# A gated graph network's first aggregate: left halves of four adjacency rows first, weights turned between the last two half aggregates

## Chip, cores and metric

One core of a Trainium2 chip runs the whole program. The metric is device microseconds of one execution; lower is better. Engines are named as in the profile: PE is TensorE, DVE VectorE, ACT ScalarE, POOL GpSimd, SP SyncE.

## What is computed

Three steps of a gated graph update on eight samples of 1024 nodes with 256 features, with one 1024 by 1024 matrix `adj`, given as both the in and the out matrix; then a residual and a layer norm:

```python
h = x
for _ in range(3):
    a_in = einsum('nm,bmd->bnd', adj, h)
    a_out = a_in
    av = concatenate([a_in, a_out], -1)
    z = sigmoid(lin(av, w3_w, w3_b) + lin(h, u3_w, u3_b))
    r = sigmoid(lin(av, w4_w, w4_b) + lin(h, u3_w, u3_b))
    hv = tanh(lin(av, w5_w, w5_b) + lin(r * h, u5_w, u5_b))
    h = (1 - z) * h + z * hv
out = layernorm(x + h)
```

## The kernel before

Every matrix product is made of three products of the type fp32r: an operand is split into a part "hi" (a copy by ACT, rounded to fp32r) and a part "lo" (by DVE: the operand less its hi), and hi·hi, lo·hi and hi·lo are added up in PSUM. Steps of samples are turns (`turn(p, pos)`), 24 in all, written for each engine as a queue of its own; semaphores alone order the engines against each other, and each engine takes its queue strictly as written. From the second turn on, the product with `adj` is made with seven block products (a Strassen scheme), which needs sums of the quarters of `adj`, called S1 to S4.

The beginning, which the change touches, makes the first turn's operands and its aggregate `A = adj · x`:

- SP loads the eight rows of tiles of `adj` (128 x 1024 each, 512 KB), the first four ahead of the two halves of x (512 KB each), then five weights, then moves blocks of x (`exchange_to_features`).
- PE turns each row tile with eight transposes of 128 x 128 (`adj_turn`, L704 to L713) into PSUM: slots 0 to 3 for the first four rows, slots 2 and 3 by turns for the others.
- ACT copies each half row out of PSUM as hi (`adj_hi`), DVE makes lo (`adj_lo`, through `lo`, L1298), and ACT later copies the whole value to `adjT` (`adj_whole`); row 0's whole value is an addition on DVE (`row0_whole`).
- ACT and DVE split x into hi and lo, four node tiles (128 x 1024) at a time (`first_nodes_hi`, `first_nodes_lo`).
- PE adds up A with `half_A(c, h, ks)` (L683 to L696): chunk c of the output nodes, which are columns of PSUM slot c; half h of them, which comes from row tiles 0 to 3 (h = 0) or 4 to 7 (h = 1); and the node tiles ks as the sum's index. Tiles 0 to 3 of that index lie in the left halves of the adjacency rows. One tile is six matmuls of 256 columns.
- `wake_clock(n)` (L698 to L702) turns the identity n times into slot 0; nobody reads it.
- The weights are added (DVE, L1301, L1304), turned by PE (`weight_turn`, L715 to L722) in slots 2 and 3, and split by ACT and DVE (`weight_hi`, `weight_lo`, L1374 to L1381). `u5` and the biases follow in a second piece (`weights_last`).
- After that PE makes r of the first turn (`do_first_R`, L794 to L802): 12 matmuls of 512 columns with `w4` and the aggregate, and 12 with `u3` and h, for each chunk in slot 2 + c.

DVE's queue after the adjacency is: the sums of weights, S1, the lo parts of u3, w4, dz, w5, S3, the lo parts of chunk 0 of A (`agg`), lo of u5, the biases, S2 and S4 (two subtractions of 128 x 2048, named `adjT`), lo of h's chunk 0 (`h_lo(0)`, `node_tiles<-hT`), lo of A's chunk 1, `h_lo(1)`, and lo of S3 (`adj_ops<-adjT`). POOL works once in the second turn, on sums of the weight dz (`sums_of_dz`, L583 to L607), from the time DVE has two of its lo parts (`D_lo`).

## Time and profile before

| | |
|---|---|
| median of 3 runs | 1128.78 us (1128.29 to 1129.38) |
| the profiled execution | 1128.55 us |
| its span, first to last instruction | 1126.8 us |
| PE busy | 1104.4 us, 98% of the span |
| weight loads of PE | 916.8 us, 81% |
| DVE busy | 952.7 us, 85% |
| ACT busy | 629.2 us, 56% |
| POOL busy | 82.0 us, 7% |
| mean granted clock of PE | 0.993 |
| PE's longest waits | 4.3 us for POOL, once; 3.7 us for DVE at the end, in two |

The span is 1.75 us shorter than the execution's time; both belong to the same execution. A time in a row counts from the span's start. A row of the timeline merges equal instructions (x24: 24 of them), and in square brackets stands the idle time of the engine before it and who ended it. The start of the next row says more of a duration than the row's own, since the end of one instruction overlaps the start of the next by up to some two tenths of a microsecond.

### The profile page before, as it was taken

Reading aid. Unit: us, or ns where it says so; the run is one execution under the profiler, and the core shown is the slowest. Engines: PE = TensorE matmul, PEld = TensorE weight load, DVE = VectorE, ACT = ScalarE, POOL = GpSimd, SP = SyncE. Lnnn points to the kernel's source line nnn. Section 1 sums busy time; section 2 is a strip of 40 time slices with the busy share of each in tenths; the row PEclk is TensorE's granted clock in tenths of the full one; section 3 lists DMA queues with packets and bytes.
Section 4 is the critical chain, followed back from the end, with each engine's and each line's share of the span. In section 5 each row is a group of like instructions: output and inputs, shape, how many; then the busy total and the mean of one; then the engine's idle time right before and its main releaser. Section 6 shows DMA issues by size and latency. Waiting matters only on the chain.

```text
span 1126.8 us, 14504 instructions
## 1 busy us (share of the span) xinstructions
PE 1104.4 (98%) x5001; PEld 916.8 (81%) x5001; DVE 952.7 (85%) x1308; ACT 629.2 (56%) x1051; POOL 82.0 (7%) x111
## 2 busy tenths in 40 slices
PE   9998999999999999999999999999999999999995
PEld 8986888888788888888878888888878888888884
DVE  6997888888768889898787888988977789889877
ACT  6654575664444756656434566566544465665732
POOL 1002000000303000000031100000021300000004
PEclk9998999999999999999999999999999999999998
DMA  9573646637566565275754852744756647446552
GB/s 302 203 260 114 186 150 187 184 120 219 198 215 215 167 198 179 94 248 190 203 175 145 280 176 91 248 152 119 245 166 197 219 165 243 152 128 191 178 155 75
DMA packets 114365, 206.53 MB, mean 183 GB/s; under 512 B 10214, under 2 KB 28144, under 8 KB 113648
## 3 DMA queue, kind: packets, MB, share of 16 engines
q1 hardware_dynamic: 111376, 195.86, 54.7%
q0 software_dynamic: 2640, 9.44, 2.3%
q8 instruction: 40, 0.66, 0.2%
q14 instruction: 37, 0.30, 0.1%
q10 hardware_dynamic: 272, 0.26, 0.1%
HBM read 156.77 MB, written 16.25 MB: 154 GB/s over the span
## 4 chain that ended last, share of the span: by engine, by line
PE 90%; DVE 7%; issue 1%; ACT 1%; POOL 1%; DMA 1%; SPq 0%; POOLq 0%; DVEq 0%; ACTq 0%
PE slot L638 37%; PE slot L655 20%; PE slot L628 12%; PE slot L669 7%; PE slot L827 6%; PE slot L905 4%; PE slot L694 2%; DVE stats L1446 1%; DVE node_tiles L1298 1%; DVE x_res L1301 1%; DMA h_nodes<-in_adj_dram 1%; DVE agg L1298 1%; DVE adj_ops L1298 0%; DVE adj_sums L1298 0%; PE slot L710 0%
## 5 line engine op out<-in xcount | busy, mean ns | idle before, releaser
L638 PE MATMUL slot<-adj_ops,node_tiles 128*128 128x512 f32 x1380 | 320.6, 389 | 0.0
L638 PEld LDWEIGHTS slot<-adj_ops,node_tiles 128*128 128x128 f32 x1380 | 259.0, 188 | 54.1 <-DVE held L1301 0.4
L638 PE MATMUL slot<-adj_sums,node_tiles 128*128 128x512 f32 x552 | 128.9, 389 | 0.0
L638 PEld LDWEIGHTS slot<-adj_sums,node_tiles 128*128 128x128 f32 x552 | 103.6, 188 | 21.5
L957 ACT ACTIVATE node_tiles<-held 128x512 fp32r<-128x512 f32 x92 | 55.9, 627 | 70.9 <-PE slot L638 36.7
L957 ACT ACTIVATE held<-slot 128x512 f32<-128x512 f32 x69 | 41.3, 599 | 82.1 <-DVE node_tiles L1298 47.3
L669 PE MATMUL slot<-node_tiles,u3T_hi 128*128 128x512 f32 x256 | 86.7, 390 | 0.1
L1050 ACT ACTIVATE rbuf<-slot,bias 128x512 f32<-128x512 f32 x96 | 61.0, 686 | 45.6 <-PE slot L827 27.8
L827 PE MATMUL slot<-agg,u5T_hi 128*128 128x512 f32 x240 | 78.5, 391 | 1.9 <-DVE agg L1298 1.9
L655 PE MATMUL slot<-adj_ops,weight_sums 128*128 128x512 f32 x288 | 79.4, 394 | 0.2 <-DVE adj_ops L1298 0.2
L563 POOL TENSOR_TENSOR rstd<-var_eps,minus_half 128x8 f32<-128x8 f32 (+1 forms) x8 | 13.9, 1733 | 879.9 <-DVE var_eps L1465 879.9
L1599 DVE TENSOR_TENSOR rbuf<-rbuf,hT 128x1024 f32<-128x1024 f32 x48 | 58.6, 1221 | 22.7 <-ACT rbuf L1029 19.8
L1298 DVE TENSOR_TENSOR agg<-rbuf,agg 128x512 fp32r<-128x512 f32 x92 | 59.3, 686 | 18.1 <-ACT agg L957 18.1
L957 ACT ACTIVATE node_tiles<-hT 128x1024 fp32r<-128x1024 f32 x48 | 50.8, 1057 | 41.8 <-PE slot L638 37.0
L957 ACT ACTIVATE adj_ops<-adj_whole 128x512 fp32r<-128x512 f32 x64 | 38.6, 626 | 46.9 <-DVE adj_whole L1304 46.9
L655 PEld LDWEIGHTS slot<-adj_ops,weight_sums 128*128 128x128 f32 x288 | 54.8, 191 | 12.0 <-issue 0.5
L1298 DVE TENSOR_TENSOR node_tiles<-held,node_tiles 128x512 fp32r<-128x512 f32 x92 | 63.3, 696 | 1.4 <-ACT node_tiles L957 1.4
L957 ACT ACTIVATE agg<-rbuf 128x512 fp32r<-128x512 f32 x92 | 52.9, 624 | 19.6 <-PE slot L628 19.6
L1325 DVE STREAM_TRANSPOSE rbuf<-hT 128x1024 f32<-128x1024 f32 x46 | 57.2, 1243 | 5.6 <-issue 3.5
L1304 DVE TENSOR_TENSOR rbuf<-rbuf,hT 128x1024 f32<-128x1024 f32 (+1 forms) x48 | 57.4, 1195 | 5.3 <-ACT rbuf L1050 4.9
L1398 DVE TENSOR_TENSOR rbuf<-rbuf,slot 128x1024 f32<-128x1024 f32 x46 | 56.2, 1222 | 4.8
L1301 DVE TENSOR_TENSOR hT<-hT,rbuf 128x1024 f32<-128x1024 f32 x46 | 58.0, 1262 | 1.6
(190 smaller groups left out, 2257.8 us busy)
## 6 DMA issues: line engine op xcount, KB each, us to landing
adj_ops<-saved_A SPq DMA_DIRECT2D x45, 2048.0 KB, 9.8
adj_ops<-saved_S SPq DMA_DIRECT2D x32, 1024.0 KB, 6.1
h_nodes<-rbuf SPq DMA_DIRECT2D x368, 64.0 KB, 5.2
x_in<-in_x_dram SPq DMA_DIRECT2D x7, 1024.0 KB, 7.7
hT<-x_res SPq DMA_DIRECT2D x112, 64.0 KB, 2.0
x_res<-in_x_dram SPq DMA_DIRECT2D x7, 1024.0 KB, 5.7
out_dram<-x_res POOLq DMA_DIRECT2D x7, 1024.0 KB, 10.2
saved_A<-adj_ops SPq DMA_DIRECT2D x2, 2048.0 KB, 14.8
```

Of the source, the lines that this page charges most:

```text
L628: last = nc.tensor.matmul(ps[:, a, :], s, m, start=opens and n == 0, stop=closes and n == len(todo) - 1, skip_group_check=continues)
L638: last = nc.tensor.matmul(ps, node[:, low, cols], mov[:, k, :], start=not adds and k == n == 0, stop=k == KC - 1 and n == 2, skip_group_ch ...
L655: last = nc.tensor.matmul(ps, stationary(low), moving_[mov], start=opens and n == 0, stop=n == 2, skip_group_check=True)
L669: last = nc.tensor.matmul(ps, w_["u3"][:, k, a * P:(a + 1) * P], moving(c, low)[:, k, :], start=opens and k == n == 0, stop=k == DT - 1 an ...
L827: last_ = nc.tensor.matmul(ps[:, a, :], s["u5"][:, k, a * P:(a + 1) * P], agg[:, c, low, k, :], start=False, stop=k == DT - 1 and n == 2, ...
L957: return nc.scalar.activation(dst, src, ACT.Copy)
L1050: return nc.scalar.activation(gates(c)[:, a, :], slot[c][:, a, :], ACT.Tanh, bias=bias[:, 2, a:a + 1])
L1298: return nc.vector.tensor_tensor(dst, src, hi.bitcast(F32), ALU.subtract)
L1301: return nc.vector.tensor_tensor(dst, one, other, ALU.add)
L1304: return nc.vector.tensor_tensor(dst, one, other, ALU.subtract)
L1325: nc.vector.transpose(by_blocks(gates(c).rearrange("p r n -> p (r n)")), by_blocks(hT[i][:, 2 * c:2 * c + 2, :, :].rearrange("p r a n -> p ...
L1599: nc.vector.tensor_tensor(like_h(gates(c)), like_h(gates(c)), chunk(i, c), ALU.mult).then_inc(s_rh, 1)
```

## The change

The rows of `adj` are turned in half rows ("units" of 512 columns, one PSUM bank each, in slots 2 and 3 alone). The left halves of rows 0 to 3 and the first four tiles of x are loaded first, and PE adds them into both chunks, with the four right halves turned in between. `row0_whole` is gone; ACT copies all whole values. The weights are turned one half aggregate later, and `u5` with the biases after the last one. The second `wake_clock` has no wait of its own.

```diff
+            x_0 = nat(x, 0)
             for j in range(KC):
-                load_adj(j)
-            x_0 = nat(x, 0)
+                sp.dma_start(adj_row[j][:, 0:CH], adj[j * P:(j + 1) * P, 0:CH]).then_inc(s_adj[j], DMA)
             sp.dma_start(x_in[:, 0:KC, :], x_0[:, 0:KC, :]).then_inc(s_x_half, DMA)
+            for j in range(KC):
+                sp.dma_start(adj_row[j][:, CH:N], adj[j * P:(j + 1) * P, CH:N]).then_inc(s_adj_right[j], DMA)
             sp.dma_start(x_in[:, KC:KT, :], x_0[:, KC:KT, :]).then_inc(s_xin, DMA)
...
+            def adj_turn(j, h):
+                pe.wait_ge(s_adj_right[j] if j < KC and h else s_adj[j], DMA)
+                if unit(j, h) >= 4:
+                    pe.wait_ge(s_adj_f, unit(j, h) - 3)
+                for k in range(KC):
+                    turned_ = nc.tensor.transpose(turned_in(j, h)[:, k * P:(k + 1) * P],
+                                                  adj_row[j][:, (h * KC + k) * P:(h * KC + k + 1) * P], ident[:])
+                turned_.then_inc(s_adjT, 1)
...
             for j in range(KC):
-                adj_turn(j)
-            pe.wait_ge(s_adj_lo, 2)
+                adj_turn(j, 0)
             wake_clock(26)
...
             def weights_last():
-                pe.wait_ge(s_w_lo, 1)
+                pe.wait_ge(s_w_lo, 2)
                 pe.wait_ge(s_b, 5 * DMA)
...
             def first_aggregate():
+                pe.wait_ge(s_adj_lo, KC)
+                for h in range(2):
+                    pe.wait_ge(s_nat_lo, h + 1)
+                    half_A(0, 0, range(2 * h, 2 * h + 2))
+                for j in range(KC):
+                    adj_turn(j, 1)
+                half_A(1, 0, range(KC))
+                for j in (KC, KC + 1):
+                    for h in range(2):
+                        adj_turn(j, h)
                 pe.wait_ge(s_adj_lo, 2 * KC)
-                pe.wait_ge(s_nat_lo, 1)
-                half_A(0, 0, range(KC))
-                adj_turn(4)
-                adj_turn(5)
-                pe.wait_ge(s_nat_lo, 2)
+                pe.wait_ge(s_nat_lo, 3)
                 half_A(0, 0, range(KC, KT))
-                adj_turn(6)
-                adj_turn(7)
-                half_A(1, 0)
+                for j in (KC + 2, KC + 3):
+                    for h in range(2):
+                        adj_turn(j, h)
+                half_A(1, 0, range(KC, KT))
                 pe.wait_ge(s_adj_lo, 2 * KT)
+                half_A(0, 1).then_inc(s_A, 1)
                 weights_first()
-                half_A(0, 1).then_inc(s_A, 1)
+                half_A(1, 1).then_inc(s_A, 1)
                 weights_last()
-                half_A(1, 1).then_inc(s_A, 1)
...
                 def do_first_R(c):
-                    pe.wait_ge(s_w_lo, 3)
-                    pe.wait_ge(s_bias_in, 1)
+                    pe.wait_ge(s_w_lo, 2 + c)
+                    if c == 1:
+                        pe.wait_ge(s_bias_in, 1)
...
             for j in range(KC):
-                adj_hi(j)
-            first_nodes_hi(0, s_x_half)
-            first_nodes_hi(1, s_xin)
-            adj_whole(2)
-            adj_whole(3)
-            adj_whole(1)
-            for j in range(KC, KT):
-                adj_hi(j)
-                if j % 2:
-                    adj_whole(j - 1)
-                    adj_whole(j)
+                adj_hi(j, 0)
+            act.wait_ge(s_x_half, DMA)
+            first_nodes_hi(range(0, 2))
+            first_nodes_hi(range(2, KC))
+            for j in range(KC):
+                adj_whole(j, 0)
+            for j in range(KC):
+                adj_hi(j, 1)
+            act.wait_ge(s_xin, DMA)
+            first_nodes_hi(range(KC, KT))
+            for j in range(KC):
+                adj_whole(j, 1)
+            for j in range(KC, KT, 2):
+                for copies in (adj_hi, adj_whole):
+                    for h in range(4):
+                        copies(j + h // 2, h % 2)
...
             for j in range(KC):
-                adj_lo(j)
-            first_nodes_lo(0)
-            first_nodes_lo(1)
+                adj_lo(j, 0)
+            first_nodes_lo(1, range(0, 2))
+            first_nodes_lo(2, range(2, KC))
+            for j in range(KC):
+                adj_lo(j, 1)
+            first_nodes_lo(3, range(KC, KT))
             blocks_of_x(0, rbuf[:])
             blocks_of_x(1, rbuf[:])
             for j in range(KC, KT):
-                adj_lo(j)
-                if j == KC + 1:
-                    row0_whole()
+                for h in range(2):
+                    adj_lo(j, h)
```

Three places show how the instructions stand. The first is PE's queue from the fourth row of `adj` to the first half aggregate; `slot` is PSUM, `h_nodes` and `rbuf` hold rows of `adj`, L702 is `wake_clock`, L694 `half_A`. Before:

```order
L710 MATMUL slot<-ident,h_nodes 128x128 [waits adj_row_loaded2]
L710 MATMUL slot<-ident,h_nodes 128x128 x7
L710 MATMUL slot<-ident,h_nodes 128x128 [waits adj_row_loaded3]
L710 MATMUL slot<-ident,h_nodes 128x128 x7
L702 MATMUL slot<-ident 128x128 [waits adj_lo_ready]
L702 MATMUL slot<-ident 128x128 x25
L694 MATMUL slot<-adj_ops,node_tiles 128x2x128 [waits first_nodes_lo_ready,adj_lo_ready]
L694 MATMUL slot<-adj_ops,node_tiles 128x2x128 x23
```

And now (L721 is `adj_turn`, L714 `wake_clock`, L706 `half_A`):

```order
L721 MATMUL slot<-ident,h_nodes 128x128 [waits adj_row_loaded2]
L721 MATMUL slot<-ident,h_nodes 128x128 x3
L721 MATMUL slot<-ident,h_nodes 128x128 [waits adj_row_loaded3]
L721 MATMUL slot<-ident,h_nodes 128x128 x3
L714 MATMUL slot<-ident 128x128 x26
L706 MATMUL slot<-adj_ops,node_tiles 128x2x128 [waits first_nodes_lo_ready,adj_lo_ready]
L706 MATMUL slot<-adj_ops,node_tiles 128x2x128 x11
L706 MATMUL slot<-adj_ops,node_tiles 128x2x128 [waits first_nodes_lo_ready]
L706 MATMUL slot<-adj_ops,node_tiles 128x2x128 x11
L721 MATMUL slot<-ident,rbuf 128x128 [waits adj_kept_whole,adj_row_right_half_loaded0]
L721 MATMUL slot<-ident,rbuf 128x128 x3
L721 MATMUL slot<-ident,rbuf 128x128 [waits adj_kept_whole,adj_row_right_half_loaded1]
```

The right halves have moved behind the first 24 matmuls, and the wake-up no longer waits. The second place is PE's queue from the end of half h = 0 to the first product of r. Before (L720 is `weight_turn`):

```order
L694 MATMUL slot<-adj_ops,node_tiles 128x2x128 x48
L720 MATMUL slot<-ident,weight_rows 128x128 [waits weights_loaded,weight_halves_added,adj_kept_whole,adj_lo_ready]
L720 MATMUL slot<-ident,weight_rows 128x128 x7
L720 MATMUL slot<-ident,weight_rows 128x128 [waits dz_is_w3_minus_w4]
L720 MATMUL slot<-ident,weight_rows 128x128 x7
L694 MATMUL slot<-adj_ops,node_tiles 128x2x128 x48
L743 MATMUL slot<-ident,held 128x10 [waits biases_loaded,weights_lo_ready]
L720 MATMUL slot<-ident,held 128x128 x4
L694 MATMUL slot<-adj_ops,node_tiles 128x2x128 x48
L628 MATMUL slot<-agg,w4T_hi 128x512 [waits C00_lo_ready,C01_lo_ready,bias_transposed,weights_lo_ready]
```

And now (L730 is `weight_turn`):

```order
L706 MATMUL slot<-adj_ops,node_tiles 128x2x128 x24
L706 MATMUL slot<-adj_ops,node_tiles 128x2x128 [waits adj_lo_ready]
L706 MATMUL slot<-adj_ops,node_tiles 128x2x128 x47
L730 MATMUL slot<-ident,weight_rows 128x128 [waits weight_halves_added,weights_loaded,adj_kept_whole]
L730 MATMUL slot<-ident,weight_rows 128x128 x7
L730 MATMUL slot<-ident,weight_rows 128x128 [waits dz_is_w3_minus_w4]
L730 MATMUL slot<-ident,weight_rows 128x128 x7
L706 MATMUL slot<-adj_ops,node_tiles 128x2x128 x48
L752 MATMUL slot<-ident,held 128x10 [waits biases_loaded,weights_lo_ready]
L730 MATMUL slot<-ident,held 128x128 x4
L640 MATMUL slot<-agg,w4T_hi 128x512 [waits C01_lo_ready,C00_lo_ready,weights_lo_ready]
```

Of the two half aggregates of 48 matmuls that stood behind the 16 turned weights, one stands there now; u5 and the biases stand behind both. The third place is DVE's queue from S1 to S2 and S4. Before:

```order
L1301 TENSOR_TENSOR adjT<-adjT 128x4x512 [waits adj_row0_kept_whole,adj_kept_whole]
L1298 TENSOR_TENSOR u3T_lo<-slot,u3T_hi 128x512 [waits weights_kept_whole,weights_hi_ready]
L1298 TENSOR_TENSOR w4T_lo<-slot,w4T_hi 128x512
L1298 TENSOR_TENSOR dzT_lo<-slot,dzT_hi 128x512 [waits weights_kept_whole,weights_hi_ready]
L1298 TENSOR_TENSOR w5T_lo<-slot,w5T_hi 128x512
L1304 TENSOR_TENSOR adjT<-adjT 128x4x512 [waits adj_sums_ready]
L1298 TENSOR_TENSOR agg<-slot,agg 128x512 [waits C00_hi_ready]
L1298 TENSOR_TENSOR agg<-slot,agg 128x512 [waits C01_hi_ready]
L1298 TENSOR_TENSOR u5T_lo<-slot,u5T_hi 128x512 [waits weights_hi_ready]
L1301 TENSOR_TENSOR bias<-bias_in 128x2 [waits bias_transposed]
L1301 TENSOR_TENSOR bias<-bias_in 128x2 x2
L1304 TENSOR_TENSOR adjT<-adjT 128x4x512 [waits adj_sums_ready] x2
```

The change leaves these rows where they are against each other, each with its wait; only their line numbers and row 0's wait in the first of them go.

## Rows read from the trace of the kernel before

**Rows 1.** Timeline of PE, 0 to 42 us: start, duration, what, idle before.

```profile
5.82 1.09 PE L710 MATMUL slot<-ident,rbuf 128*128 128x128 f32 x8 [0.17 <-DMA rbuf<-in_adj_dram]
7.31 1.09 PE L710 MATMUL slot<-ident,h_nodes 128*128 128x128 f32 x8 [0.40 <-DMA h_nodes<-in_adj_dram]
...
9.58 3.00 PE L702 MATMUL slot<-ident 128*128 128x128 f32 x26
12.78 3.10 PE L694 MATMUL slot<-adj_ops,node_tiles 128*128 128x256 f32 x24 [0.20 <-DVE node_tiles L1298]
15.72 1.91 PE L710 MATMUL slot<-ident,x_res 128*128 128x128 f32 x16
17.39 3.12 PE L694 MATMUL slot<-adj_ops,node_tiles 128*128 128x256 f32 x24
...
22.01 5.99 PE L694 MATMUL slot<-adj_ops,node_tiles 128*128 128x256 f32 x48
27.84 1.93 PE L720 MATMUL slot<-ident,weight_rows 128*128 128x128 f32 x16
29.53 6.00 PE L694 MATMUL slot<-adj_ops,node_tiles 128*128 128x256 f32 x48
...
36.02 6.00 PE L694 MATMUL slot<-adj_ops,node_tiles 128*128 128x256 f32 x48
41.86 0.40 PE L628 MATMUL slot<-agg,w4T_hi 128*128 128x512 f32 x1
```

**Rows 2.** Timeline of DVE, 5 to 49 us.

```profile
5.88 2.55 DVE L1298 TENSOR_TENSOR adj_ops<-slot,adj_ops 128x512 fp32r<-128x512 f32 x4 [5.88 <-ACT adj_ops L957]
...
25.79 1.90 DVE L1301 TENSOR_TENSOR weight_rows<-weight_rows 128x512 f32<-128x512 f32 x3 [1.70 <-DMA held<-in_L_gnn_u_w_dram]
...
31.59 0.69 DVE L1298 TENSOR_TENSOR u3T_lo<-slot,u3T_hi 128x512 fp32r<-128x512 f32 x1 [0.98 <-ACT h_nodes L957]
...
36.20 1.29 DVE L1298 TENSOR_TENSOR agg<-slot,agg 128x512 fp32r<-128x512 f32 x2
...
38.21 4.61 DVE L1304 TENSOR_TENSOR adjT<-adjT 128x2048 f32<-128x2048 f32 x2
43.16 1.22 DVE L1298 TENSOR_TENSOR node_tiles<-hT,node_tiles 128x1024 fp32r<-128x1024 f32 x1 [0.33 <-ACT node_tiles L957]
...
46.87 2.29 DVE L1298 TENSOR_TENSOR adj_ops<-adjT,adj_ops 128x2048 fp32r<-128x2048 f32 x1 [0.16 <-ACT adj_ops L957]
```

**Rows 3.** Chain that ended last, 40 to 102 us: start, duration, what.

```profile
46.87 2.29 DVE adj_ops L1298
...
92.92 0.61 DVE adj_ops L1298
...
100.62 1.27 POOL dz_sums L604
```

**Rows 4.** Timeline of ACT, 5 to 65 us.

```profile
5.25 1.09 ACT L957 ACTIVATE adj_ops<-slot 128x512 fp32r<-128x512 f32 x2 [3.23 <-PE slot L710]
...
10.31 1.06 ACT L957 ACTIVATE node_tiles<-x_in 128x1024 fp32r<-128x1024 f32 x1
...
63.93 1.15 ACT L957 ACTIVATE agg<-rbuf 128x512 fp32r<-128x512 f32 x2 [0.56 <-PE slot L628]
```

**Rows 5.** Timeline of PE, 101 to 108 us and 1115 us.

```profile
101.93 2.93 PE L655 MATMUL slot<-adj_ops,dz_sums 128*128 128x512 f32 x6 [4.33 <-POOL dz_sums L604]
...
107.11 0.87 PE L655 MATMUL slot<-adj_ops,dz_sums 128*128 128x512 f32 x3
...
1115.20 0.65 PE L944 MATMUL slot<-ident,h_nodes 128*128 128x128 f32 x4 [3.03 <-DVE h_nodes L1301]
```

**Rows 6.** Windows: length, busy of PE PEld DVE ACT POOL, PEclk, DMA share, GB/s.

```profile
100.00:101.00 1.00, 0.00 (x0) 0.00 (x0) 1.00 (x3) 0.00 (x0) 0.92 (x2) 0.57 0.00 0
1115.00:1116.00 1.00, 0.65 (x4) 0.42 (x4) 0.96 (x3) 0.66 (x2) 0.20 (x1) 1.00 0.09 33
```

More of the change, by code:

```diff
@@ L176, in gnn_program @@
         s_adj = [sem(f"adj_row_loaded{j}") for j in range(KT)]
+        s_adj_right = [sem(f"adj_row_right_half_loaded{j}") for j in range(KC)]
         s_w = sem("weights_loaded")
@@ L373, in splits, with unit, turned_in, first_nodes @@
             return 0 < pos < POS - 1
-        def adj_slot(j):
-            return slot[j] if j < 4 else slot[2 + j % 2]
+        def unit(j, h):
+            return h * KC + j if j < KC else 2 * j + h
+        def turned_in(j, h):
+            b = unit(j, h) % 4
+            return slot[2 + b // 2][:, b % 2, :]
+        def first_nodes(low, ks):
+            K, k = divmod(ks[0], KC)
+            return tiles[:, 2 * K:2 * K + 2, low, :].rearrange("p a (k f) -> p k a f", k=KC)[:, k:k + len(ks)]
         def turned(j, h):
-            return wide(adj_slot(j)).rearrange("p (k r q) -> p k r q", r=Q, q=SQ)[:, h * KC:(h + 1) * KC]
+            return turned_in(j, h).rearrange("p (k r q) -> p k r q", r=Q, q=SQ)
         def first_columns(low, j, h):
@@ L472, in _ @@
             exchange_to_features(0, rbuf, 0)
[L473 removed]
+            sp.wait_ge(s_nat_lo, 3)
             load_x_in(1)
@@ L965, in normalise, with adj_hi, adj_whole, first_nodes_hi @@
                 row.then_inc(s_out, 1)
-            def adj_hi(j):
-                for h in range(2):
-                    act.wait_ge(s_adjT, 2 * j + h + 1)
-                    copy(first_columns(0, j, h), turned(j, h)).then_inc(s_adj_hi, 1)
-            def adj_whole(j):
-                for h in range(2):
-                    act.wait_ge(s_adj_lo, 2 * j + h + 1)
-                    copy(whole_columns(j, h), turned(j, h)).then_inc(s_adj_f, 1)
-            def first_nodes_hi(K, loaded):
-                act.wait_ge(loaded, DMA)
-                copy(tiles[:, 2 * K:2 * K + 2, 0, :].rearrange("p a (k f) -> p k a f", k=KC),
-                     x_in[:, K * KC:(K + 1) * KC, :].rearrange("p k (a f) -> p k a f", a=DT)).then_inc(s_nat_hi, 1)
+            def adj_hi(j, h):
+                act.wait_ge(s_adjT, unit(j, h) + 1)
+                copy(first_columns(0, j, h), turned(j, h)).then_inc(s_adj_hi, 1)
+            def adj_whole(j, h):
+                act.wait_ge(s_adj_lo, unit(j, h) + 1)
+                copy(whole_columns(j, h), turned(j, h)).then_inc(s_adj_f, 1)
+            def first_nodes_hi(ks):
+                copy(first_nodes(0, ks),
+                     x_in[:, ks[0]:ks[-1] + 1, :].rearrange("p k (a f) -> p k a f", a=DT)).then_inc(s_nat_hi, 1)
             def weight_hi(s, n, ws):
@@ L1094, in first_half @@
                         if c == 0:
-                            weight_hi(2, 3, ("u5",))
-                            copy(bias_in[:].rearrange("p b a -> p (b a)"), slot[2][:, 1, 0:5 * DT]
+                            weight_hi(3, 3, ("u5",))
+                            copy(bias_in[:].rearrange("p b a -> p (b a)"), slot[3][:, 1, 0:5 * DT]
                                  ).then_inc(s_bias_in, 1)
@@ L1304, in sub, with adj_lo @@
                 return nc.vector.tensor_tensor(dst, one, other, ALU.subtract)
-            def adj_lo(j):
-                for h in range(2):
-                    dve.wait_ge(s_adj_hi, 2 * j + h + 1)
-                    lo(first_columns(1, j, h), turned(j, h), first_columns(0, j, h)).then_inc(s_adj_lo, 1)
+            def adj_lo(j, h):
+                dve.wait_ge(s_adj_hi, unit(j, h) + 1)
+                lo(first_columns(1, j, h), turned(j, h), first_columns(0, j, h)).then_inc(s_adj_lo, 1)
             def by_blocks(t):
@@ L1327, in blocks_of_h, with first_nodes_lo @@
                                     ).then_inc(done, 1)
-            def first_nodes_lo(K):
-                dve.wait_ge(s_nat_hi, K + 1)
-                at = [tiles[:, 2 * K:2 * K + 2, low, :].rearrange("p a (k f) -> p k a f", k=KC) for low in range(2)]
-                lo(at[1], x_in[:, K * KC:(K + 1) * KC, :].rearrange("p k (a f) -> p k a f", a=DT), at[0]
-                   ).then_inc(s_nat_lo, 1)
-            def row0_whole():
-                for h in range(2):
-                    add(whole_columns(0, h), first_columns(0, 0, h).bitcast(F32), first_columns(1, 0, h).bitcast(F32)
-                        ).then_inc(s_row0_f, 1)
-            for j in range(KC):
-                adj_lo(j)
-            first_nodes_lo(0)
-            first_nodes_lo(1)
+            def first_nodes_lo(n, ks):
+                dve.wait_ge(s_nat_hi, n)
+                lo(first_nodes(1, ks), x_in[:, ks[0]:ks[-1] + 1, :].rearrange("p k (a f) -> p k a f", a=DT),
+                   first_nodes(0, ks)).then_inc(s_nat_lo, 1)
+            for j in range(KC):
+                adj_lo(j, 0)
[4 more added lines that the diff above has]
+            first_nodes_lo(3, range(KC, KT))
             blocks_of_x(0, rbuf[:])
```

23 lines of the change are left out of this document (5 added, 18 removed).

## The prediction

> **What bounds the kernel now.** I read the timeline of PE first, for what the change moves. From 12.78 us PE works without a pause: the first 24 matmuls of the aggregate, turned rows, more matmuls, the weights at 27.84, 48 matmuls at 29.53, u5 and the biases, 48 more at 36.02, and r from 41.86 on [rows 1]. Before 12.78 it waits for the loads and for DVE's parts of x, and spends 3.00 us on 26 wake-up transposes. By this view alone, an earlier start and nothing else is what counts.
>
> The timeline of DVE says something else. DVE idles up to about 31 us: 1.70 us for the weights' load, then 0.98 us, until ACT has the hi parts of the turned weights. From u3's lo part at 31.59 to S3's lo part at 46.87 it has only two pauses, 0.33 and 0.16 us [rows 2]. The chain of waits then shows which of the two counts: from 46.87 to the piece that begins at 92.92 it runs through DVE's own instructions, but for 0.61 us of ACT, and then through POOL's seven instructions on the weight sums, to the one at 100.62 [rows 3]. At 101.93 PE has waited 4.33 us for that one [rows 5]. So in the first 102 us the end is set by when DVE gets its turned weights and by the work queued behind them. PE is full beside it, and bounds the kernel only after that; what it loses or gains before 97.6 us (101.93 less 4.33) counts only as far as DVE waits for it.
>
> **Step 1, the start of the aggregate.** The left halves of four rows are 1 MB, as much as the two whole rows whose second let PE go at 5.82; with 512 KB of x it is what three whole rows were, at 7.31 [rows 1]. PE: 16 transposes take 1.67 us (15.72 to 17.39), so the last 4 end at 5.82 + 0.42 = 6.2, and the wake-up (3.00) ends at 9.2. ACT and DVE: ACT's copy of x took 1.06 us for four tiles [rows 4], so two tiles, 0.53, from 7.5 to 8.05; DVE's lo of half a row takes 2.55 / 4 = 0.64 [rows 2], four of them from 5.88 to 8.4, and then the lo of two tiles to 9.1. Both give about 9.2 in place of 12.78: 3.6 us earlier. What the wake-up cost is not gained, since it now sets this start.
>
> **Step 2, PE up to the weights.** From 12.78 to 27.84 are 15.06 us for 96 matmuls and 32 transposes. To these come the 16 transposes of the right halves, 1.67, which stood before 12.78, and 48 matmuls, 5.83 (22.01 to 27.84), which now stand ahead of the weights [rows 1]: 22.56 us. PE turns half rows as ACT empties four banks; laying ACT's copies behind one another at 0.54 each [rows 4] gives PE a wait of 0.2 at the last of the 16 units, and none elsewhere. The weights are turned at 9.2 + 22.56 + 0.2 = 32.0 in place of 27.84: **4.2 us later**. The weights' load, which DVE had at 25.79, is early enough. Bounds for the start: 9.2 at best (the wake-up's end), and 11.5 if x comes no sooner than ACT began on it before, 10.31 [rows 4], with 0.53 and 0.64 behind. I take 9.2, since loads of the same bytes set it.
>
> **Step 3, DVE behind the weights.** u3's lo part begins 3.75 us after the weights' turn (31.59 less 27.84), so at 35.75. In before's order, which is kept, 15.28 us lie between it and S3's lo part, 0.49 of them waits, which go, as ACT has less queued between: 14.8. S3's lo part begins at 50.55 in place of 46.87: **3.7 us later**. The earlier start of DVE gives nothing back: its lead turns into idle time ahead of u3's lo part. By about 26 it is through with the adjacency, as at 25.79 before, and has only the four sums of weights (1.90 for three, so 2.5) and S1 (half of the 4.61 of S2 and S4) to do [rows 2]: idle from about 31 to 35.75, nearly 5 us, an estimate. `row0_whole`, gone from DVE, lies in that idle time too. The key is that S2 and S4 (4.61 us at 38.21) and chunk 0's lo parts stood under PE's last 48 matmuls; now they stand behind weights that come 5.8 us later in PE's work.
>
> **Step 4, PE behind the weights.** PE ends its last 48 matmuls, u5 and the biases 1.69 + 6.49 = 8.2 us after the weights' turn (27.84 to 29.53 to 36.02), at 40.2. Chunk 0's lo parts begin 8.36 after it (36.20 less 27.84) and take 1.29, so r begins at 41.7, as it did at 41.86. Its 12 matmuls with w4 end at 44.4 (0.227 each: 3 in 0.68, as from 107.11 on [rows 5]). The 12 with u3 wait for h's lo part. It starts 11.24 us of DVE's work after u3's (43.16 less 0.33 less 31.59), so at 47.0, and ends at 48.2. PE idles 3.8 us there and goes on 3.6 late, in step with DVE.
>
> **Step 5, the clock.** In the wait of 4.33 us the granted clock fell from 1.00 to half (0.57 in the window 100 to 101), and the 12 matmuls from 101.93 took 5.18 us, to 107.11, in place of 12 x 0.227 = 2.72 [rows 5, 6]: 2.46 us lost. After the wait of 3.03 us before 1115.20 it was still 1.00. The new gap of 3.8 lies between the two, so its price lies between 0 and 2.46; I take 1.2, the middle, as 3.8 is near the middle of 3.03 and 4.33. PE's loss reaches the end because ACT's copy of r·h at 63.93 waits for PE already [rows 4], and DVE needs it at once.
>
> The Trainium skill, "TensorE: Matmul & The Clock Gate", section "What's actually happening", holds that the array is throttled by default and only activity releases it. Read alone it would charge this gap in full, and the time would be 1134.7. This case's trace has both outcomes.
>
> **Sum.** 1128.55 (the profiled execution) + 3.7 + 1.2 = 1133.4 us. The profiled execution lies 0.23 under the median of the runs, 1128.78, so this is 4.6 over the median, 0.4%. All else (S4's saved copy, the exchange of x's blocks, which starts some 3 us later, the next x) is waited for by nobody in before's rows between 31.59 and 92.92, and keeps its distance as the whole stretch shifts. The repeated turns behind it are unchanged.
>
> **Rivals.**
>
> *The clock stays up in the new gap.* For it: the 3.03 us gap. Against: this gap is longer, and another of 1.5 us stands 2.7 us ahead of it. 1128.55 + 3.7 = 1132.2. *It falls in full*: 1128.55 + 3.7 + 2.46 = 1134.7. Both are inside my case and its range.
>
> *PE's own queue decides (the other side).* If DVE's waits and not its work fill 31.59 to 46.87, for instance because ACT comes up so much sooner that DVE's pieces shift forward, r and all behind it follow PE: 40.2 in place of 41.86, 1.7 us earlier, so 1126.9. Its place is the wait ahead of u3's lo part; it decides once DVE loses less than 4.2 us there, or regains it by 92.92. For it speaks only PE's unbroken row; against it that the pauses of DVE add up to 0.49 us, and that the rows of DVE's queue stand as they did. With the clock also staying up at POOL's wait, which costs 2.46 now, it would give 1124.4.
>
> The Trainium skill, "Perfetto Trace Analysis", section "DMA Optimizations", says that splitting DMAs may let some start sooner and the whole complete sooner if the DMA engines are otherwise idle. It would make this rival's case. The first load does come sooner by step 1, but the end does not hang on it.
>
> *The half rows come no sooner.* Rows of 2 KB instead of 4 KB, or x behind the left halves, let the aggregate start at 11.5: 2.3 us later than in step 1, all of which goes into the weights' turn: 1128.55 + 6.0 + 1.2 = 1135.75. Against it: five pieces of 512 KB, the first half of x with rows of 1 KB among them, were there when ACT began at 10.31, three of them by 7.31 [rows 1, 4].
>
> **Chances.** My case, DVE late by 3.7 with a clock cost of 0 to 2.46: 0.80, with a range of its own from 1131.6 (3.7 short by 0.6) to 1135.2. Late loads: 0.08. PE decides: 0.12, most of it near 1126.9 and 0.04 of it lower, where the other clock cost goes too. What a measurement of this kernel can tell from no change is about 0.2%, 2.3 us: 1126.5 to 1131.0. The likeliest case lies above by 2.4 and its low end by 0.6, so slower 0.87, same 0.09, faster 0.04. The range is 1131.0 to 1135.6; it leaves out the rival on the other side and most of the late loads.
>
> **What would show it.** Right: the aggregate's first matmul near 9.2; weights turned near 32.0; a wait of about 5 us of DVE ahead of u3's lo part; a wait of PE of 3 to 4 us for DVE's `node_tiles` in the middle of the first r; S3's lo part near 50.5; POOL's last weight sum some 4 to 5 us later than 100.62; a granted clock of 0.5 for some microseconds from 45 to 55 in the middle case. Wrong: DVE's u3 lo part before 34 us, or S3's before 48; no PE wait between 40 and 50 us; PE waiting for ACT or loads in the turned half rows for over 1 us (then it is later still); or a stretch between 50 and 92 us in which DVE regains its delay.

## The result and the profile after

The changed kernel took 1136.56 us (median; 1136.12 to 1137.58) against 1128.95 us of the kernel before beside it (1128.29 to 1129.38): a ratio of 1.0073, 95% interval 1.0061 to 1.0085. It is slower by 7.6 us. The profiled execution took 1136.59 us, span 1134.8, which is 8.04 over the one of before (1128.55).

The timeline of PE, after (start, duration, what, idle before):

```profile
7.53 0.66 PE L721 MATMUL slot<-ident,h_nodes 128*128 128x128 f32 x4 [1.10 <-DMA h_nodes<-in_adj_dram]
8.02 3.00 PE L714 MATMUL slot<-ident 128*128 128x128 f32 x26
10.78 3.12 PE L706 MATMUL slot<-adj_ops,node_tiles 128*128 128x256 f32 x24
...
24.63 8.87 PE L706 MATMUL slot<-adj_ops,node_tiles 128*128 128x256 f32 x72
33.34 1.91 PE L730 MATMUL slot<-ident,weight_rows 128*128 128x128 f32 x16
35.00 5.99 PE L706 MATMUL slot<-adj_ops,node_tiles 128*128 128x256 f32 x48
...
43.10 0.47 PE L640 MATMUL slot<-agg,w4T_hi 128*128 128x512 f32 x1 [1.37 <-DVE agg L1317]
...
49.48 0.60 PE L640 MATMUL slot<-node_tiles,u3T_hi 128*128 128x512 f32 x1 [3.39 <-DVE node_tiles L1317]
```

The aggregate does start sooner, at 10.78 instead of 12.78 [rows 1], and from there PE has no pause up to the biases. But the weights are turned at 33.34 instead of 27.84, and r, which had no wait before, now has one of 1.37 us ahead of it and one of 3.39 us in it. DVE's timeline says what both are for:

```profile
15.00 2.48 DVE L1317 TENSOR_TENSOR adj_ops<-slot,adj_ops 128x512 fp32r<-128x512 f32 x4 [4.06 <-ACT adj_ops L974]
...
29.50 2.28 DVE L1320 TENSOR_TENSOR adjT<-adjT 128x2048 f32<-128x2048 f32 x1
37.07 0.69 DVE L1317 TENSOR_TENSOR u3T_lo<-slot,u3T_hi 128x512 fp32r<-128x512 f32 x1 [5.29 <-ACT h_nodes L974]
...
39.48 2.28 DVE L1323 TENSOR_TENSOR adjT<-adjT 128x2048 f32<-128x2048 f32 x1
...
43.68 4.62 DVE L1323 TENSOR_TENSOR adjT<-adjT 128x2048 f32<-128x2048 f32 x2
48.21 1.22 DVE L1317 TENSOR_TENSOR node_tiles<-hT,node_tiles 128x1024 fp32r<-128x1024 f32 x1
...
51.68 2.28 DVE L1317 TENSOR_TENSOR adj_ops<-adjT,adj_ops 128x2048 fp32r<-128x2048 f32 x1
```

DVE idles 5.29 us ahead of u3's lo part, and from there to S3's lo part it has no pause: 14.61 us of its own work, so S3's lo part stands at 51.68 instead of 46.87 [rows 2], 4.81 us late. In the windows over the gap in r (columns as in [rows 6]) the granted clock falls:

```profile
48.00:50.00 2.00, 0.52 (x2) 0.41 (x3) 2.00 (x4) 0.00 (x0) 0.00 (x0) 0.93 0.00 0
50.00:52.00 2.00, 2.00 (x6) 1.54 (x5) 2.00 (x4) 0.00 (x0) 0.00 (x0) 0.50 0.03 8
52.00:54.00 2.00, 2.00 (x8) 1.60 (x7) 2.00 (x2) 0.00 (x0) 0.00 (x0) 0.71 0.00 0
54.00:56.00 2.00, 2.00 (x10) 1.64 (x9) 2.00 (x4) 1.81 (x3) 0.00 (x0) 1.00 0.01 4
```

0.50 is 1.2 of TensorE's 2.4 GHz; 14 matmuls ran in the four microseconds from 50 to 54 where 10 run in two at 1.00. The chain that ended last shows the way the delay took (start, duration, what):

```profile
37.07 0.44 DVE u3T_lo L1317
...
48.30 1.14 DVE node_tiles L1317
49.48 20.98 PE slot L640 x84
...
70.54 0.64 ACT agg L974
71.21 1.29 DVE agg L1317 x2
...
107.13 1.27 POOL dz_sums L616
108.44 7.90 PE slot L667 x21
```

Before, DVE's instructions alone made the stretch from 49 to 71 us. Now the chain crosses to PE at 49.48 and comes back to DVE over ACT's copy at 70.54, which stood at 63.93 [rows 4]: 6.61 late, more than DVE's 4.81, since PE was slow in between. POOL's last sum is at 107.13, 6.51 late.

[Rows 3] begin at 46.87. The same chain of before, read from further back, shows what led to that row:

```profile
12.78 3.10 PE slot L694 x24
...
36.27 5.76 PE slot L694 x48
42.02 1.58 PE slot L628 x7
43.60 0.49 ACT agg L957
44.09 0.95 ACT node_tiles L957
45.04 1.81 ACT adj_ops L957
46.87 2.29 DVE adj_ops L1298
```

So before the change, S3's lo part waited last for ACT and ACT for PE, which had worked without a pause since 12.78. DVE's own queue had only 0.49 us of pauses ahead of that row (0.33 and 0.16), so the two were nearly level. In the changed kernel PE is through with its queue up to r at 41.73 (43.10 less the wait of 1.37), as before at 41.86; DVE's queue, behind its late weights, is what moved by 4.81 us.

The rest comes far behind. In three of the loop's passes PE waits at the product with u5; the waits of PE (us in total, times, longest) after, and then before:

```profile
PE slot L844 <- DVE agg L1317: 3.0, 3, 1.0
```

```profile
PE slot L827 <- DVE agg L1298: 1.9, 3, 0.6
```

DVE's timeline at the first of these, after, has a pause that nothing releases; before, `agg` began 0.10 us after the row ahead of it had begun (297.51 and 297.61), here 0.46 after:

```profile
304.49 0.17 DVE L1477 TENSOR_SCALAR var_eps<-var_eps 128x8 f32<-128x8 f32 x1
304.95 1.29 DVE L1317 TENSOR_TENSOR agg<-rbuf,agg 128x512 fp32r<-128x512 f32 x2 [0.28 <-issue]
```

The change touched neither of these instructions. Three times 0.36 is 1.1 us.

**The account that the experiments use.** One profiled execution is compared with another by three terms: how late POOL's last sum is against 100.62; how long the 21 matmuls behind it take, against 7.42 in the chain of before; and 1.06 where the pause in the passes is there. Of the first term, the stretch from S3's lo part to POOL's last sum is worth its own column, because it was 53.75 us before. (In e8 and e10 POOL's sums stand elsewhere, so they are not in the table.)

| kernel | S3 lo | S3 lo to POOL's last sum | the 21 matmuls | pause | 1128.55 + terms | profiled |
|---|---|---|---|---|---|---|
| before | 46.87 | 53.75 | 7.42 | no | 1128.55 | 1128.55 |
| changed | 51.68 | 55.45 | 7.90 | yes | 1136.60 | 1136.59 |
| e1 | 48.35 | 53.74 | 6.46 | yes | 1130.12 | 1130.34 |
| e2 | 46.91 | 53.74 | 6.57 | yes | 1128.79 | 1128.90 |
| e3 | 51.50 | 53.85 | 6.57 | yes | 1133.49 | 1133.64 |
| e4 | 48.13 | 53.73 | 7.70 | no | 1130.07 | 1131.33 |
| e5 | 50.54 | 55.42 | 6.68 | yes | 1134.21 | 1134.47 |
| e6 | 51.88 | 56.57 | 6.69 | no | 1135.65 | 1135.97 |
| e7 | 47.38 | 53.74 | 5.05 | no | 1126.68 | 1126.88 |
| e9 | 46.08 | 53.83 | 7.19 | no | 1127.61 | 1127.59 |

Eight of the nine kernels behind before come out within 0.35 us. E4 is 1.26 us over its account; its profile shows two small waits more (0.4 and 0.2 us of PE), and the rest of that stays open, but for its place: two of the loop's three passes are longer by 0.5 us each than before. The first term moves by itself too: e7 has the code of before up to 97 us, and its S3 lo part stands 0.51 us later, as the weights' load landed later (DVE's sums of weights begin at 26.29 instead of 25.79). The 21 matmuls took 6.5 to 7.9 us wherever PE had waited some 4.3 us for POOL, and 5.05 with the wait filled: an execution differs from the next by over 1 us here, with the same code at this place.

### The profile page after: what moved, and what is told of

The parts are those of the page before. It is cut to its first block, busy times and chain, and to the rows that moved or that the text cites. A ratio compares the mean times of both kernels' runs of the same rounds, so it can differ in the third digit from the quotient of the medians.

```text
span 1134.8 us, 14516 instructions
## 1 busy us (share of the span) xinstructions
PE 1106.8 (98%) x5001; PEld 918.9 (81%) x5001; DVE 951.3 (84%) x1307; ACT 630.7 (56%) x1054; POOL 82.5 (7%) x111
## 4 chain that ended last, share of the span: by engine, by line
PE 90%; DVE 6%; issue 1%; POOL 1%; ACT 1%; DMA 0%; SPq 0%; POOLq 0%; DVEq 0%; ACTq 0%
PE slot L650 37%; PE slot L667 20%; PE slot L640 14%; PE slot L681 7%; PE slot L844 6%; PE slot L922 4%; PE slot L706 2%; DVE stats L1458 1%; DVE x_res L1320 1%; DVE adjT L1323 1%; DVE agg L1317 1%; DVE node_tiles L1317 1%; PE slot L721 1%; DMA h_nodes<-in_adj_dram 0%; ACT agg L974 0%
```

## The experiments

Theory A, as the prediction has it: the end of the first 107 us is set by DVE's work behind the turned weights, and by the clock in the gap that this tears into r. Its rivals: PE's own queue decides; the gap costs no clock; the start is late for the size of the rows' pieces, or of the transfers.

**e1: the weights turned as before, the rest of the change kept.**

```diff
                 pe.wait_ge(s_adj_lo, 2 * KT)
-                half_A(0, 1).then_inc(s_A, 1)
                 weights_first()
-                half_A(1, 1).then_inc(s_A, 1)
+                half_A(0, 1).then_inc(s_A, 1)
                 weights_last()
+                half_A(1, 1).then_inc(s_A, 1)
```

> The changed kernel with the weights turned ahead of the 48 matmuls of half_A(0, 1), and u5 with the biases ahead of half_A(1, 1), as before the change; loads and early start stay. Theory (VectorE sets the end of the first 102 us, and gets its weights late): TensorE reaches the weights at 27.5, waits for their sums to about 28.9, u3's lo part begins near 32.6 in place of 37.07, S3's lo part near 47.5 in place of 51.68, no wait in the middle of r, and 5.5 to 6.7 us less than the changed kernel: 1129.9 to 1131. Rival (TensorE's own queue, with 16 more transposes behind the start, or the later loads cost the time): the place of the weights is worth nothing, 1136 to 1137.

1130.36 us against 1128.85, 1.0014 (1.0005 to 1.0023). Of the 7.6 us of the change this edit gives back 6.2. It is still no gain, although the aggregate starts at 11.09: PE comes to the weights before DVE has their sums. PE's timeline of e1:

```profile
29.31 1.94 PE L730 MATMUL slot<-ident,weight_rows 128*128 128x128 f32 x16 [1.25 <-DVE weight_rows L1320]
```

So they are turned 1.5 later than before, u3's lo part begins at 33.07, S3's at 48.35, and PE has no gap in r. The sums are late because DVE is through with the lo parts of `adj` only now, where before it stood idle from about 24 to 25.79 for the weights' load [rows 2]. DVE's timeline of e1:

```profile
27.28 1.88 DVE L1320 TENSOR_TENSOR weight_rows<-weight_rows 128x512 f32<-128x512 f32 x3
```

From the weights on, the chain to S3's lo part runs over PE and ACT again, as before. Of e1's distance to before, the table has 1.48 us here and 1.06 in the pause, less 0.96 by which the 21 matmuls were faster in this execution.

**e2: the weights late as in the change, but S3, S2 and S4 ahead of their lo parts on DVE.** If DVE's idle 5.29 us can be used, most of the loss must go, with PE's order untouched.

```diff
             add(S1_f, A21_f, A22_f).then_inc(s_S_f, 1)
-            weight_lo(2, 1, ("u3", "w4"))
-            weight_lo(3, 2, ("dz", "w5"))
             dve.wait_ge(s_S_f, 1)
             sub(S3_f, A11_f, A21_f).then_inc(s_S_f, 1)
+            dve.wait_ge(s_S_f, 2)
+            sub(S2_f, S1_f, A11_f).then_inc(s_S_f, 1)
+            dve.wait_ge(s_S_f, 3)
+            sub(S4_f, A12_f, S2_f).then_inc(s_S_f, 1)
+            weight_lo(2, 1, ("u3", "w4"))
+            weight_lo(3, 2, ("dz", "w5"))
...
-                    dve.wait_ge(s_S_f, 2)
-                    sub(S2_f, S1_f, A11_f).then_inc(s_S_f, 1)
-                    dve.wait_ge(s_S_f, 3)
-                    sub(S4_f, A12_f, S2_f).then_inc(s_S_f, 1)
```

> The changed kernel with VectorE's subtractions S3, S2 and S4 ahead of the lo parts of the weights, where it idles 5.29 us; TensorE's order stays as changed. Theory: the idle time is filled, u3's lo part begins at 38.4 (1.3 later), but h's lo part at 43.4 in place of 48.21, S3's lo part near 47.2, no wait of 3.39 us and no half clock in r; 6.2 to 7.3 us less than the changed kernel, 1129.2 to 1130.4. Rival (the late weights themselves hold r up, whatever VectorE has queued): u3's lo part later makes all later, 1137 to 1138.

1130.33 us, 1.0011 (1.0002 to 1.0020). DVE's timeline of e2:

```profile
31.29 6.95 DVE L1323 TENSOR_TENSOR adjT<-adjT 128x2048 f32<-128x2048 f32 x3
38.15 0.69 DVE L1317 TENSOR_TENSOR u3T_lo<-slot,u3T_hi 128x512 fp32r<-128x512 f32 x1
...
46.91 2.29 DVE L1317 TENSOR_TENSOR adj_ops<-adjT,adj_ops 128x2048 fp32r<-128x2048 f32 x1 [0.17 <-ACT adj_ops L974]
```

The weights are turned at 32.82, nearly as late as in the change, u3's lo part is even later (38.15), and S3's lo part is back at 46.91. So the weights' lateness costs nothing by itself; it costs what DVE had queued behind them. Of the 1.5 us that e2's median still lies over before, 1.06 are the pause in the passes; its profiled execution, 1128.90, was one of its fastest.

The rival that PE's queue decides is refuted for the changed kernel by its own trace, as said above: that queue was not late. E1 and e2 can't refute it, as there PE's queue and DVE's are level again, as they were before: r begins at 43.33 and 41.97, and S3's lo part at 48.35 and 46.91. The rival's 1126.9 is not reached either, since it rests on a start at 9.2, and the starts were 11.09 and 10.26.

**e3: the gap in r filled.** 26 transposes of the identity, whose result nobody reads, between r's two parts.

```diff
                     product(slot[2 + c], weight("w4"), aggregate(c), closes=False)
+                    if c == 0:
+                        wake_clock(26)
                     pe.wait_ge(s_h_lo, nth(g, c))
```

> The changed kernel with 26 turns of the identity in TensorE's wait of 3.39 us in the middle of r. Theory: the granted clock stays 1.00 there, the second part of r begins at 49.5 as in the changed kernel, and the end comes 1.7 us sooner (the difference between VectorE's delay of 4.8 and the delay of 6.5 at POOL's last sum): about 1134.9. Rival (the 1.7 us are waits of ScalarE and VectorE on each other, not the clock): no difference, 1136.6.

1134.24 us (1133.38 to 1134.89), 1.0045 (1.0032 to 1.0059), 2.3 below the changed kernel. A window of e3 over the same place, against 0.50 above:

```profile
50.00:52.00 2.00, 2.00 (x11) 1.60 (x10) 2.00 (x3) 0.00 (x0) 0.00 (x0) 1.00 0.00 0
```

The clock stays up through the gap, the u3 part begins at 49.30 as in the change, and POOL's last sum comes 53.85 us after S3's lo part, against 55.45. So the clock in this gap cost 1.6 to 1.7 us in the profiled execution of the change. In e5 and e6, which keep the gap, it was 1.7 and 2.8. The median fell by more, 2.3; in the profiled executions 1.3 us of the difference lie in the 21 matmuls behind POOL (6.57 against 7.90), which the edit does not touch.

The Trainium skill, "TensorE: Matmul & The Clock Gate", section "What's actually happening", says that the array is throttled by default and that activity releases it. E3 agrees: with transposes in this gap of 3.39 us, which stood 3.0 us of work behind another of 1.37, the clock stayed at 1.00 where it had been 0.50. The idle 3.03 us near the end of before left the clock at 1.00 [rows 5, 6].

**e4: the kernel before, with its first four rows as eight transfers of half a row (256 KB) in the old order.**

```diff
             for j in range(KC):
-                load_adj(j)
+                for h in range(2):
+                    sp.dma_start(adj_row[j][:, h * CH:(h + 1) * CH],
+                                 adj[j * P:(j + 1) * P, h * CH:(h + 1) * CH]).then_inc(s_adj[j], DMA)
...
-                pe.wait_ge(s_adj[j], DMA)
+                pe.wait_ge(s_adj[j], 2 * DMA if j < KC else DMA)
```

> The kernel before, with each of the first four rows of adj loaded in two transfers of half rows, left and right one after the other. Theory A (pieces of 2 KB, or transfers of 256 KB, load at 290 GB/s): the stretch 2 to 8 us shows about 290 GB/s in place of 400, the fourth row is there 0.6 to 1.5 us later than 8.65, and the time is 0.4 to 1.3 us longer than before. Theory B (only left halves without their right halves are slow): 400 GB/s, no difference.

1129.80 us against 1128.85, 1.0009 (1.0000 to 1.0018): 0.95 more, at the edge of what the runs can tell, so the trace must decide. The last of the four rows is turned at 9.93 instead of 8.65 and the aggregate starts at 14.05 instead of 12.78, 1.3 us later, with the same bytes. Windows from 2 to 8 us (the last number is GB/s) of before and of e4:

```profile
2.00:8.00 6.00, 5.43 (x36) 4.78 (x35) 2.12 (x4) 2.19 (x5) 2.68 (x6) 1.00 0.94 362
```

```profile
2.00:8.00 6.00, 5.45 (x30) 4.97 (x29) 1.54 (x3) 2.10 (x5) 2.69 (x6) 1.00 0.93 287
```

Splitting the loads is what slows them. Two things changed at once, though: transfers of 256 instead of 512 KB, and pieces of 2 KB instead of 4 KB for each partition.

**e5: the changed kernel, with two rows' halves in one transfer** (512 KB, pieces of 2 KB still), which tells these two apart.

```diff
-            for j in range(KC):
-                sp.dma_start(adj_row[j][:, 0:CH], adj[j * P:(j + 1) * P, 0:CH]).then_inc(s_adj[j], DMA)
+            def load_pair(i, h, done):
...
+                sp.dma_start(t.rearrange("p (j n) -> p j n", j=2)[:, :, h * CH:(h + 1) * CH],
+                             adj[2 * i * P:2 * (i + 1) * P, h * CH:(h + 1) * CH].rearrange("(j p) n -> p j n", p=P)
+                             ).then_inc(done, DMA)
+
+            for i in range(2):
+                load_pair(i, 0, s_adj[2 * i])
```

> The changed kernel with the left halves of rows 0 and 1 in one transfer of 512 KB, those of rows 2 and 3 in another, and the right halves likewise; pieces stay 2 KB. Theory A (transfers of 256 KB are the slow thing): the stretch 2 to 8 us shows 350 GB/s or more in place of about 290, the aggregate starts near 9.8 in place of 10.78, and the end is 0.5 to 1 us earlier: about 1135.8. Theory B (pieces of 2 KB out of rows of 4 KB are slow, whatever the transfer): about 290 GB/s, and since now no left half is there before the pair, no earlier start; 1136.6 or up to 0.5 more.

1134.71 us (1134.21 to 1136.70) against 1128.53, 1.0060 (1.0043 to 1.0077): 1.9 below the changed kernel. Between the profiled executions S3's lo part makes 1.14 of it (50.54 against 51.68); another 1.22 lie in the 21 matmuls (6.68 against 7.90) and are not the edit's. E5's window and the start in PE's timeline:

```profile
2.00:8.00 6.00, 6.00 (x41) 5.70 (x40) 1.70 (x3) 2.35 (x6) 2.70 (x6) 1.00 1.00 348
```

```profile
6.86 3.00 PE L720 MATMUL slot<-ident 128*128 128x128 f32 x26
9.62 3.12 PE L712 MATMUL slot<-adj_ops,node_tiles 128*128 128x256 f32 x24
```

348 GB/s, and a start at 9.62 against 10.78: the size of the transfer is what counted for most of it, not that of the pieces. All kernels fall into the same three groups: 359 to 362 GB/s for whole rows (before, e7, e8), 339 to 348 for pairs of half rows (e5, e9, e10), 284 to 306 for single half rows (the change, e1 to e4, e6).

The Trainium skill, "SBUF — State Buffer", section "The DMA setup-cost knee (why "@ 1 MiB" ≠ asymptote)", has a transfer's rate grow with its size, at a fixed cost of about 2 us each. The direction agrees; with several in flight, single half rows moved 17% less in the change than whole rows before (300 against 362).

**e6: the changed kernel, with one instruction more on DVE**, a clearing of two numbers in each partition that nothing reads, ahead of its loop. If the pause in the passes comes from where the instructions lie, moving them all by one may remove it.

```diff
+            nc.vector.memset(moments[:, 0, :], 0.0)
+
             def update(g, i, c):
```

> The changed kernel with one small VectorE instruction more (a memset of 2 columns that nobody reads) ahead of the loop, so that VectorE's program has as many instructions ahead of the loop as before the change. Theory (the pause of 0.40 us between var_eps and agg in each of three loop passes, 0.04 before, comes from where the program's instructions lie): PE's three waits at u5's product fall from 1.0 to 0.6 each and the time by about 1.1 us, to 1135.5. Rival (the pause comes with the later times of this kernel): they stay at 1.0, 1136.6.

1135.69 us (1134.52 to 1136.08), 1.0060 (1.0043 to 1.0077): 0.9 below the changed kernel, but the intervals of the two ratios overlap (1.0061 to 1.0085 for the change), so the trace must decide. The waits of PE in e6, and DVE at the same place:

```profile
PE slot L844 <- DVE agg L1317: 1.9, 3, 0.6
```

```profile
304.61 0.17 DVE L1479 TENSOR_SCALAR var_eps<-var_eps 128x8 f32<-128x8 f32 x1
304.71 1.30 DVE L1317 TENSOR_TENSOR agg<-rbuf,agg 128x512 fp32r<-128x512 f32 x2
```

The pause is gone, and the waits are 1.9 us again. It does not go by the time: of the other kernels, e1, e2, e3 and e5 have it, with this place at 297 to 303 us, and those made from before, and e9 and e10 with e6's instruction, do not, at 293 to 299. So one instruction more ahead of the loop takes the pause away; that it does so by moving the place of those behind it fits all twelve traces, but the mechanism is not shown.

**e7: the kernel before, with the wait for POOL filled** by 36 transposes that nobody reads, to price the old gap of 4.33 us [rows 5].

```diff
                     quarter(RX, "w4", 6, D_parts(2), opens=False).then_inc(s_split, 1)
+                    if k == 1:
+                        for _ in range(36):
+                            nc.tensor.transpose(VZ[:, 0:P], ident[:], ident[:])
                     pe.wait_ge(s_dz, 7)
```

> The kernel before, with 36 turns of the identity in TensorE's wait of 4.33 us for POOL's sums. Theory (that wait costs a stretch at half clock): the clock stays 1.00 from 98 to 107, the 12 matmuls behind the wait take 2.7 us in place of 5.2, and the time is 2 to 2.5 us less: about 1126.4. Rival (ScalarE's and VectorE's work behind those products would bound them anyway): less than 0.5 us gained, 1128.5.

1127.12 us, 0.9984 (0.9974 to 0.9994): a gain of 1.4 us, less than expected. PE's timeline of e7:

```profile
102.44 1.65 PE L655 MATMUL slot<-adj_ops,dz_sums 128*128 128x512 f32 x6 [0.40 <-POOL dz_sums L604]
```

Six matmuls in 1.65 us against 2.93 [rows 5], and the 21 in 5.05 against 7.42. The 2.4 us are there in this pair of profiles, less 0.5 by which this execution came to POOL's sums later. But 7.42 was a long one: over the kernels above, the same 21 took 6.46 to 7.90.

**e8: the kernel before, with POOL's sums not held back.**

```diff
                 pool.wait_ge(s_prep, 2 * EXCHANGE)
-                pool.wait_ge(s_D_lo, 2)
                 whole, total = dz_part[3], dz_part[1]
```

> The kernel before, with POOL's sums of dz begun once the second exchange of x is in, without the wait for VectorE's second D_lo. Theory: TensorE's wait of 4.33 us for POOL and the half clock behind it go (6.8 us), while VectorE's operations beside POOL's 8 us stretch as those at 94 to 102 do, some 3 us in all, on the path: about 1125. Rival (VectorE loses as much beside POOL as TensorE gains): no difference, 1128 to 1130.

1125.42 us, 0.9972 (0.9963 to 0.9982): a gain of 3.1 us. PE waits for POOL no more. But this brings a price, in DVE's timeline of e8:

```profile
63.48 2.12 DVE L1303 TENSOR_TENSOR h_nodes<-h_nodes 128x128 f32<-128x128 f32 x3
...
69.43 2.37 DVE L1297 TENSOR_TENSOR h_nodes<-h_nodes 128x512 fp32r<-128x512 f32 x2
```

Before, the same three took 0.94 us and the same two 1.29; POOL's seven instructions now lie beside them, from 62.74 to 70.65 us. By 71.73 DVE stands 4.0 us later than before (S3's lo part stood 0.7 later already), so the sums' time moved in part from a wait of PE onto DVE. The Trainium skill, "SBUF — State Buffer", section "🔬 SBUF: two separate sides", has a DVE instruction with two inputs in SBUF and a GpSimd instruction that reads SBUF exclude each other over a shared pair of ports. The trace agrees: the stretched ones have two inputs in SBUF, and POOL's read tiles there.

**e9: what the findings say the change should be.** The loads of e5, the weights turned in the middle of each half (24 matmuls later than before), S3 ahead of the lo parts, u5's lo part and the biases behind S2 and S4, and e6's instruction.

```diff
-                half_A(0, 1).then_inc(s_A, 1)
+                half_A(0, 1, range(KC))
                 weights_first()
-                half_A(1, 1).then_inc(s_A, 1)
+                half_A(0, 1, range(KC, KT)).then_inc(s_A, 1)
+                half_A(1, 1, range(KC))
                 weights_last()
+                half_A(1, 1, range(KC, KT)).then_inc(s_A, 1)
```

> The changed kernel with loads in pairs (as in the pair-loads run), the one small VectorE instruction, the weights turned in the middle of half_A(0, 1) and u5 in the middle of half_A(1, 1), S3 ahead of the lo parts of the weights and S2 and S4 behind chunk 0's. Theory (VectorE's queue sets the end, so the early start pays as far as VectorE has no idle time left): weights near 29.3, u3's lo part near 33.0, h's lo part near 42.0 in place of before's 43.16, S3's lo part near 45.8 in place of 46.87, and 1.1 us less than before: about 1127.6. Rival (the early start is worth nothing even so, since the adjacency on VectorE ends at 26 in both): 1128.5 to 1129.

1126.97 us against 1129.07, 0.9985 (0.9976 to 0.9994). DVE's timeline of e9:

```profile
31.26 2.29 DVE L1331 TENSOR_TENSOR adjT<-adjT 128x2048 f32<-128x2048 f32 x1
33.65 0.69 DVE L1325 TENSOR_TENSOR u3T_lo<-slot,u3T_hi 128x512 fp32r<-128x512 f32 x1
...
46.08 2.29 DVE L1325 TENSOR_TENSOR adj_ops<-adjT,adj_ops 128x2048 fp32r<-128x2048 f32 x1
```

S3 fills the wait for the weights, and S3's lo part stands at 46.08, 0.8 us sooner than before: a start that is 2.55 us sooner (10.23) is worth 0.8 at the place that counts in this pair of executions. That is good to some 0.7 us only: in e7 and e8, whose code is that of before up to there, S3's lo part stood at 47.38 and 47.56. The median gained 2.1 us, where 1.1 was expected.

**e10: e9 with the edit of e8.**

> The same with POOL's sums of dz begun once the second exchange of x is in, as in the pool-early run. Theory: the two gains add, as one is a delay of VectorE ahead of 47 us and the other the wait and the half clock behind 97 us: 1125.4 less 1.1, about 1124.3. Rival: the earlier VectorE only waits for the exchange or POOL, 1125.4.

1123.59 us (1123.53 to 1124.46), 0.9953 (0.9939 to 0.9966): 5.5 us below before and 13 below the change. The gains of e8 and e9 (3.1 and 2.1) add up. In its trace the aggregate starts at 9.75 and S3's lo part at 45.60, both 0.48 sooner than in e9: with no idle time left on DVE, the start passes on in full. No kernel here was faster.

## Why the prediction was too low, step by step

The sign and the place of both gaps were right, and so was the path that the delay took; the time was 3.2 us above the forecast (1136.56 against 1133.4) and outside its range. By the profiled execution the 8.04 us are 4.81 + 1.70 + 0.48 + 1.06 (to 0.01), where the prediction had 3.7 + 1.2. The step that failed most is step 1, the start, which makes DVE's delay 1.1 us larger than its term of 3.7; the clock's term was 0.5 too small, another 0.5 lies at POOL's wait, and the pause of 1.06 had no term.

- **What bounds the kernel: half right.** "So in the first 102 us the end is set by when DVE gets its turned weights and by the work queued behind them" was read from a chain that begins at 46.87. Ahead of it the chain of before runs through PE from 12.78 to 43.60 and then ACT, with DVE at most 0.49 us behind. By this chain a delay of PE counted in full even behind the weights; no run moves PE there alone. It did no harm to the forecast, as the change left PE's queue up to r where it was and moved DVE's.
- **Step 1, the start: failed in its size.** "I take 9.2, since loads of the same bytes set it." The start was 10.78, 1.6 later; with the same loads it was 10.26 to 11.09 in e1, e2, e3 and e6. The bytes are the same, but as transfers of 256 KB they come at 300 GB/s instead of 362: the fourth left half let PE go at 7.53, where the prediction took 5.82 from the second whole row, and the wake-up stands behind it. E4 shows the slower loads alone (1.3 us), and e5 takes most of it away (9.62). The rival "the half rows come no sooner" named a start of 11.5, and gave the cause to the pieces of 2 KB or to x; both are refuted as the main cause, the first by e5, the second by DVE's first lo part of x, which began at 9.65, when PE was still at its wake-up. Its price of 1135.75 still came nearer than the forecast, and its chance of 0.08 was too small.
- **Step 2, PE up to the weights: right.** 22.56 us from the start to the weights, exactly the sum, without the 0.2 us of wait. So they were 5.5 late instead of 4.2, all of it by the start.
- **Step 3, DVE behind the weights: right.** 3.73 us to u3's lo part (3.75 predicted), an idle time of 5.29 (nearly 5), 14.61 to S3's lo part (14.8). The 4.81 instead of 3.7 is step 1's miss, less 0.4. E2 shows the mechanism: the same late weights cost nothing once DVE has its sums behind it. DVE was through with the adjacency at 26.96, not "by about 26"; in the change that fell into its idle time, in e1 it did not.
- **Step 4, the gap in r: right but for 0.4.** 3.39 us instead of 3.8; r began at 43.10 instead of 41.7, again step 1's miss, and its part with w4 took 3.0 us up to the gap instead of 2.72.
- **Step 5, the clock: right in kind, too small.** The middle of 0 and 2.46 was taken, 1.2. It fell in all three profiles that have the gap unfilled, for 1.7, 1.7 and 2.8 us, the last over the top bound, since the clock stayed at 0.50 to 0.60 from 50 to 56 us there and caught more than the 12 matmuls that 2.46 stands for. The rival "stays up" is refuted, "falls in full" was the better one. The 0.48 at POOL's wait need not be the change's: those 21 matmuls vary by more from execution to execution.
- **Not in any step: 1.1 us in the passes.** "The repeated turns behind it are unchanged." Their instructions are, their place in DVE's program is not; e6's one instruction more gives it back.
- **PE's own queue decides** (0.12): refuted for the changed kernel. Its place for r, 40.2, was 41.73 with the later start, no gain over 41.86, and DVE's queue ended far behind it.

The chances had the sign right, but took the three sizes as known to within the clock's bounds. The misses, 1.1, 0.5, 0.5 and 1.06 us, all went one way; without the first or the last of them alone the time would have lain at the upper end of the range.

## What to carry to other kernels

When a step moves later in one engine's queue, look for what another engine has queued behind that step's result: the start that was won is worth only what arrives there, here 2 us won against 5 us of idle DVE. Follow the chain that ended last back to the start of the part that changes: cut off at 46.87 it showed DVE alone, where PE was on it and DVE level within 0.5 us. Ahead of splitting a load to start sooner, keep each transfer's size and change its shape instead (two half rows in one). A new gap in PE can cost clock too (1.7 to 2.8 us behind 3.4 us of wait here, nothing behind another of 3.03), and a wait that cannot go can still be filled.
